# Projections of an attention stage as three products of rounded high and low parts, with wider score steps on VectorE

## The edit

From the second turn on, the products with `wq`, `wk` and `wv` in float32 become three products each in the rounded format (fp32r): high input with high weights, high input with low weights, low input with high weights. ScalarE rounds the input and GpSimd makes its low part; GpSimd splits the weights in the first turn, into the space of the second layer's split weights, which are now split in the last turn and the drain. The keys are projected once, two heads to a product, and the query heads are reordered, so that the two steps of a pair use the two halves of the partitions. The scores of a pair are made together, after both steps before have been subtracted, and each step's scores lie in two neighbouring banks that VectorE reads with one instruction of 1024 columns. Exponentials are issued later in ScalarE's order. The small product of context and gate weights leaves VectorE, and the normalised outputs `hc` and `zo` of the second stage are written with another VectorE instruction.

```diff
-    2: ([("q", 4, 0, 1), ("q", 4, 1, 1)], [("k", 2, 0, 1)]),
-    3: ([("out", 1, 0, 0)], [("k", 2, 1, 1)]),
+    2: ([("q", 4, 0, 1), ("q", 4, 1, 1)], [("k", 1, 0, 1)]),
+    3: ([("out", 1, 0, 0)], []),
...
-        banks = [ctx.enter_context(nc.psum_tensor(f"bank{i}", [P, 512], FP32)) for i in range(8)]
+        bank_pairs = [ctx.enter_context(nc.psum_tensor(f"bank{i}", [P, 2, 512], FP32)) for i in range(4)]
+        banks = [bank_pairs[i // 2][:, i % 2, :] for i in range(8)]
...
+        wq_high, wq_low = wqkv_high[LAYERS - 1][:, 0:2 * INNER], wqkv_low[LAYERS - 1][:, 0:2 * INNER]
+        wk_high, wk_low = (w[LAYERS - 1][:, 2 * INNER:2 * INNER + A_KV * A_HD] for w in (wqkv_high, wqkv_low))
+        wv_high, wv_low = (w[LAYERS - 1][:, 2 * INNER + A_KV * A_HD:3 * INNER] for w in (wqkv_high, wqkv_low))
...
+            def attention_weights_split(part):
+
+                whole, high, low = (
+                    (wq[:, 0:512], wq_high[:, 0:512], wq_low[:, 0:512]), (wq[:, 512:1024], wq_high[:, 512:1024], wq_low[:, 512:1024]),
+                    (wk[:, :, :].rearrange("p a n -> p (a n)"), wk_high, wk_low), (wv[:, :], wv_high, wv_low))[part]
+                nc.gpsimd.tensor_copy(high, whole).then_inc(a_rounded, 1)
+                pool.wait_ge(a_rounded, part + 1)
+                nc.gpsimd.tensor_tensor(out=low, in0=whole, in1=high.bitcast(FP32), op=ALU.subtract).then_inc(a_split, 1)
+
+            def low_input(b, p):
+
+                pool.wait_ge(h_rounded, b)
+                nc.gpsimd.tensor_tensor(out=fhT_low[p][:, :], in0=hT[:, :], in1=fhT_high[p][:, :].bitcast(FP32), op=ALU.subtract).then_inc(h_split, 1)
...
+                    if quarter == 1 and prepares(turn, p):
+                        low_input(PAIR * i + p + 1, (p + 1) % PAIR)
                     if exists(turn, s):
                         normalise_chunks(A_STEPS // A_GROUP * i + s // A_GROUP, s // A_GROUP)
+                    if turn == "first" and s < A_STEPS // 2:
+                        if s == 0:
+                            pool.wait_ge(qk_weights_in, 16 * N_QK_WEIGHTS)
+                            pool.wait_ge(a_weights_in, 16 * N_A_WEIGHTS)
+                        attention_weights_split(s // A_GROUP)
                     if turn == "first" and s >= A_STEPS // 2:
                         if s == A_STEPS // 2:
                             pool.wait_ge(weights_in, 16 * N_WEIGHTS)
                         if s < A_STEPS // 2 + A_GROUP * LAYERS:
                             rotary_tables_scaled((s - A_STEPS // 2) // A_GROUP)
-                    if isinstance(i, int) and i == 1 and s < A_GROUP * 3 * LAYERS:
-                        split_weights(*divmod(s // A_GROUP, 3))
+                    if isinstance(i, int) and i == 1 and s < A_GROUP * 3:
+                        split_weights(0, s // A_GROUP)
+                    if turn == "last" and s >= A_STEPS - 2 * A_GROUP:
+                        if s == A_STEPS - 2 * A_GROUP:
+                            pool.wait_ge(made["v"], BATCH)
+                        split_weights(LAYERS - 1, s // A_GROUP - A_STEPS // A_GROUP + 2)
+                    if turn == "drain" and s == 0:
+                        split_weights(LAYERS - 1, 2)
...
+            def rounded_input(b, p):
+
+                act.wait_ge(hT_set, b + 1)
+                nc.scalar.activation(fhT_high[p][:, :], hT[:, :], ACT.Copy).then_inc(h_rounded, 1)
...
+                    if exists(turn, s, A_GROUP):
+                        exponentials(n - 2, s - 2)
                     filled(p, A_FILLS[quarter][0][:1])
-                    if exists(turn, s, 1):
+                    if exists(turn, s, A_GROUP):
                         exponentials(n - 1, s - 1)
...
-                    if exists(turn, s):
-                        exponentials(n, s)
...
-            def gate_weights(b):
-                dve.wait_ge(read["xT"], b + 1)
-                wait(dve, made["gate"], b)
-                nc.vector.tensor_scalar(wk_ctx[:, :], wkgen[:, :], ctx_sum[:, 0:1], None, ALU.mult).then_inc(wk_ctx_set, 1)
...
+            def score_pair(s):
+
+                return bank_pairs[s % 2][:, :, :].rearrange("p b n -> p (b n)").rearrange("p (h c k) -> p h c k", h=A_REP, c=CHUNKS)
+
             def maximum(n, s):
 
                 dve.wait_ge(scored, n + 1)
-                for k in range(2):
-                    nc.vector.tensor_reduce(mx[s % 2][:, 2 * k:2 * k + 2, :],
-                                            banks[2 * (s % 2) + k][:, :].rearrange("p (h c k) -> p h c k", h=2, c=CHUNKS),
-                                            AX.X, ALU.max).then_inc(max_set, 1)
+                nc.vector.tensor_reduce(mx[s % 2][:, :, :], score_pair(s), AX.X, ALU.max).then_inc(max_set, 1)
 
             def subtracted(n, s):
 
                 wait(dve, wT_made, 2 * (n - E_RING) + 2)
-                for k in range(2):
-                    dve.wait_ge(max_set, 2 * n + k + 1)
-                    ins = nc.vector.tensor_tensor(
-                        E[s % E_RING][:, 2 * k:2 * k + 2, :, :],
-                        banks[2 * (s % 2) + k][:, :].rearrange("p (h c k) -> p h c k", h=2, c=CHUNKS),
-                        mx[s % 2][:, 2 * k:2 * k + 2, :].unsqueeze(3).broadcast_to([P, 2, CHUNKS, CHUNK]), ALU.subtract)
-                ins.then_inc(sub_done, 1)
+                dve.wait_ge(max_set, n + 1)
+                nc.vector.tensor_tensor(E[s % E_RING][:, :, :, :], score_pair(s),
+                                        mx[s % 2][:, :, :].unsqueeze(3).broadcast_to([P, A_REP, CHUNKS, CHUNK]),
+                                        ALU.subtract).then_inc(sub_done, 1)
...
                     if exists(turn, s, A_GROUP):
                         total_inverted(j - 1, 1 - r)
                     if exists(turn, s):
-                        subtracted(n, s)
+                        maximum(n + 1, s + 1)
                     if closes:
                         statistics(i, (s - OUT_LAG) // A_KV)
-                    if starts:
-                        gate_weights(1)
                     if exists(turn, s):
-                        maximum(n + 1, s + 1)
+                        subtracted(n, s)
+                    if exists(turn, s):
                         subtracted(n + 1, s + 1)
+                    if closes:
+                        aggregated(i, (s - OUT_LAG) // A_KV)
...
-                        ins = nc.vector.tensor_scalar(hc[par][:, tile, :], mn[par][:, tile, :], mmv[par][:, tile, 0:1],
-                                                      mrstd[par][:, 1, tile:tile + 1], ALU.subtract, ALU.mult)
+                        ins = nc.vector.scalar_tensor_tensor(hc[par][:, tile, :], mn[par][:, tile, :], mmv[par][:, tile, 0:1],
+                                                             mrstd[par][:, 1, tile:tile + 1].broadcast_to([P, DIM]), ALU.subtract, ALU.mult)
...
-                        ins = nc.vector.tensor_scalar(zo[par][:, tile, :], yo[par][:, tile, :], zmv[par][:, tile, 0:1],
-                                                      zrstd[par][:, 1, tile:tile + 1], ALU.subtract, ALU.mult)
+                        ins = nc.vector.scalar_tensor_tensor(zo[par][:, tile, :], yo[par][:, tile, :], zmv[par][:, tile, 0:1],
+                                                             zrstd[par][:, 1, tile:tile + 1].broadcast_to([P, DIM]), ALU.subtract, ALU.mult)
...
-                pe.wait_ge(wk_ctx_set, b + 1)
-                nc.tensor.matmul(banks[6 + A_BANKS.bank("gate", local, turn)][:, 0:KS], ones[:, :], wk_ctx[:, :],
+                pe.wait_ge(read["xT"], b + 1)
+                nc.tensor.matmul(banks[6 + A_BANKS.bank("gate", local, turn)][:, 0:KS], ctx_sum[:, 0:1].broadcast_to([P, P]), wkgen[:, :],
                                  start=True, stop=True).then_inc(made["gate"], 1)
+
+            def project_parts(kind, bank, p, m):
+
+                high, low = fhT_high[p], fhT_low[p]
+                w_high, w_low = {"q": (wq_high, wq_low), "k": (wk_high, wk_low), "v": (wv_high, wv_low)}[kind]
+                for k in range(2):
+                    for at, (h_part, w_part) in enumerate(((high, w_high), (high, w_low), (low, w_high))):
+                        if kind == "v":
+                            weights, moved = h_part[:, P * k:P * (k + 1)], w_part[:, :]
+                        else:
+                            col = P * (2 * m + k) if kind == "q" else P * k
+                            weights, moved = w_part[:, col:col + P], h_part[:, :]
+                        ins = nc.tensor.matmul(bank[:, 256 * k:256 * (k + 1)], weights, moved, start=(at == 0), stop=(at == 2))
+                return ins
 
             def project(kind, i, local, turn, m, b):
                 bank_free(pe, A_BANKS, read, kind, local, i, turn)
-                pe.wait_ge(hT_set, b + 1)
                 bank = banks[6 + A_BANKS.bank(kind, local, turn)]
+                if turn in ("pre", "first"):
+                    pe.wait_ge(hT_set, b + 1)
+                else:
```

(82 more changed lines are left out.)

## What the kernel has to compute

```python
def _dynamic_conv(x, ...):
    gate = sigmoid(x.mean(1) @ w_kgen.T + b_kgen).mean(1)
    return (depthwise_conv3(x, w_conv) + b_conv) * gate

def _fixed_split_attention(x, w_q, w_k, w_v, w_o):       # NH 16, NKV 4, HD 64, SPLIT 64
    q, k, v = x @ w_q.T, x @ w_k.T, x @ w_v.T             # heads split, k and v repeated
    scores = einsum('bhqd,bhckd->bhcqk', q, kc) * HD ** -0.5
    w = softmax(scores, axis=-1)                          # in each chunk of 64 keys
    chunk_out = einsum('bhcqk,bhckd->bhcqd', w, vc)
    sum_w = w.sum(-1)
    out = (chunk_out * sum_w).sum(chunks) / (sum_w.sum(chunks) + 1e-9)
    return out @ w_o.T

x = layernorm(x + attention(dynamic_conv(x)))
x = layernorm(x + ffn(x))       # two layers: local attention (8 heads, window 64) and a gated MLP
```

## The kernel as it stood

| what | value |
|---|---|
| time, median of 3 runs | 1279.57 us (1277.04 to 1281.58) |
| the profiled execution's own time, and its span | 1281.7 us, 1279.9 us |
| TensorE busy | 1182.8 us (92%) |
| VectorE busy | 1162.5 us (91%) |
| GpSimd busy | 1022.7 us (80%) |
| ScalarE busy | 950.8 us (74%) |
| granted clock of TensorE, mean | 0.983 |

### One profiled run, no edit

One profiled execution on the slowest core, in us unless ns is written; L12 is line 12 of the kernel. 1 busy time (PEld: TensorE's weight loads), 2 busy tenths in 40 slices (PEclk: granted clock), 3 DMA queues, 4 the chain that ended last, 5 costly groups with the idle time before them and its releaser, 6 DMA issues.

```text
span 1279.9 us, 37445 instructions
## 1 busy us (share of the span) xinstructions
PE 1182.8 (92%) x12480; PEld 988.3 (77%) x12480; DVE 1162.5 (91%) x2356; ACT 950.8 (74%) x1771; POOL 1022.7 (80%) x1286
## 2 busy tenths in 40 slices
PE   6899999999999999968899999999999888888885
PEld 4788888888888888866678788787877767777674
DVE  4999999999999999948989999999999999999973
ACT  4677777777777777656788888888888777776761
POOL 2689877777777777787999999999998988889851
PEclk8999999999999999989999999999999999999997
DMA  5100000000000000002112111112221121111110
GB/s 152 45 13 14 15 14 14 12 10 12 12 12 12 12 8 10 14 5 55 43 40 53 43 49 43 44 48 48 51 52 46 45 55 40 45 46 49 46 33 24
DMA packets 87054, 44.43 MB, mean 35 GB/s; under 512 B 43908, under 2 KB 79920, under 8 KB 86960
## 3 DMA queue, kind: packets, MB, share of 16 engines
q1 hardware_dynamic: 86960, 43.21, 13.1%
HBM read 20.12 MB, written 6.29 MB: 21 GB/s over the span
## 4 chain that ended last, share of the span: by engine, by line
DVE 31%; POOL 23%; issue 22%; PE 20%; ACT 1%; DVEq 1%; POOLq 1%; ACTq 0%
POOL probs L663 10%; DVE f_sum L1302 4%; DVE sums L1088 3%; PE bank L1546 3%; DVE qT L1187 3%; DVE probs L1105 3%; PE bank L1567 3%; PE bank L1528 3%; DVE norm_floor L1189 3%; PE bank L1606 3%; DVE qT L1186 2%; DVE mx L1096 2%; DVE uT L1219 2%; DVE fmx L1320 2%; POOL kT L715 2%
## 5 line engine op out<-in xcount | busy, mean ns | idle before, releaser
L663 POOL TENSOR_TENSOR probs<-probs,coef 128x1024 f32<-128x1024 f32 x128 | 240.9, 1903 | 5.0
L724 POOL TENSOR_TENSOR rnorm<-norm,halves 128x8 f32<-128x8 f32 x128 | 210.8, 1647 | 0.0
L715 POOL TENSOR_TENSOR kT<-qT 128x512 f32<-128x512 f32 x128 | 163.6, 1279 | 47.8 <-DVE qT L1187 46.6
L1096 DVE TENSOR_REDUCE mx<-bank 128x8 f32<-128x512 f32 x256 | 162.7, 677 | 9.9 <-PE bank L1427 9.9
L1105 DVE TENSOR_TENSOR probs<-bank,mx 128x512 f32<-128x512 f32 x256 | 161.9, 673 | 0.4 <-issue 0.3
L849 ACT ACTIVATE probs<-probs 128x1024 f32<-128x1024 f32 x128 | 135.2, 1056 | 34.8 <-DVE probs L1105 33.1
L1088 DVE TENSOR_REDUCE sums<-probs 128x16 f32<-128x1024 f32 x128 | 153.8, 1211 | 2.1 <-ACT probs L849 2.0
L1412 PE MATMUL bank<-ident,probs 128*128 128x128 f32 x1024 | 137.6, 278 | 8.2 <-ACT wT L843 5.7
L727 POOL TENSOR_TENSOR kT<-kT,rnorm 128x512 f32<-128x512 f32 x128 | 133.5, 1043 | 10.0
L843 ACT ACTIVATE wT<-bank 128x512 f32<-128x512 f32 x256 | 136.9, 588 | 0.4 <-PE bank L1412 0.4
L1412 PEld LDWEIGHTS bank<-ident,probs 128*128 128x128 f32 x1024 | 113.6, 141 | 24.6 <-issue 14.0
(11 more groups left out here) (134 smaller groups left out, 3056.7 us busy)
## 6 DMA issues: line engine op xcount, KB each, us to landing
probs<-f_v SPq DMA_DIRECT2D x96, 128.0 KB, 2.3
res<-stage_x SPq DMA_DIRECT2D x48, 128.0 KB, 3.6
xn<-in_x SPq DMA_DIRECT2D x16, 128.0 KB, 2.1
xr<-in_x SPq DMA_DIRECT2D x16, 128.0 KB, 2.1
stage_x<-xo SPq DMA_DIRECT2D x32, 64.0 KB, 1.6
hn<-stage_x SPq DMA_DIRECT2D x32, 64.0 KB
mn<-mid SPq DMA_DIRECT2D x64, 32.0 KB
stage_x<-yo SPq DMA_DIRECT2D x16, 128.0 KB, 2.2
```

What stands on the lines that cost most here:

```text
L663: nc.gpsimd.tensor_tensor(out=e[:, :, :, :], in0=e[:, :, :, :], in1=coef[r % 2][:, 2, A_REP * at:A_REP * (at + 1), :].unsqueeze(3).broadca ...
L715: nc.gpsimd.tensor_tensor(out=qk[m][:, :, :], in0=on_self[m % 2][:, :, :], in1=on_partner[m % 2][:, :, :], op=ALU.add).then_inc(added, 1)
L724: nc.gpsimd.tensor_tensor(out=rnorm[:, at], in0=norm2[:, at], in1=halves[:, 0:F_HEADS], op=ALU.pow).then_inc(rnorm_set, 1)
L1096: nc.vector.tensor_reduce(mx[s % 2][:, 2 * k:2 * k + 2, :], banks[2 * (s % 2) + k][:, :].rearrange("p (h c k) -> p h c k", h=2, c=CHUNKS), ...
```

## Expected

The prediction took VectorE and TensorE as both full in the first stage, VectorE alone in the last layer. Its terms, 16 + 26 - 6 = 36 us, gave 1244 us, range 1222 to 1268.

## Measured

Slower: a run takes 7.2% more time than it did.

The changed kernel takes 1371.43 us (median of 4 runs, 1369.7 to 1371.63) where the kernel before takes 1279.65 us beside it: a ratio of 1.0719, with a 95% interval of 1.07 to 1.0737. It is 92 us slower; 36 us faster had been forecast. The profiled execution spans 1369.8 us, and TensorE's mean granted clock falls from 0.983 to 0.956.

The account below looks back on a forecast made before the run.

Parts of the forecast that it names:

- the step of the prediction that failed: First stage, TensorE: three rounded products in place of one float32 product should cost it about the same.
- The first stage's gain: Steady first stage: wider maximum and subtraction, no gate product, half the key products; 0.25 us a pair, 64 pairs, 16 us.
- The strongest way to the other side: First stage: three weight loads lengthen TensorE's pair by 0.8 us, `zo` keeps its wait; about 1330 us; slower 0.07.
- The last layer's 26 us: Last layer, VectorE: new `zo` instruction escapes a wait for GpSimd, 1.0 us 32 times; up to 26 of 32 us gained.
- The passage between the stages: Last turn and drain: GpSimd splits second layer's weights, three pieces about 2 us each, TensorE waiting; 6 us lost.

## Afterwards

### Why the prediction was wrong

**The main cause.** From the second turn on, three rounded products take the place of one float32 product, and TensorE waits ahead of them for the low part of the next sequence's input, which GpSimd makes behind 3.8 us of scaling and the closing statistics in its own order. TensorE waits 64.1 us for it in all, 4.9 us on average for each of 13 sequences, and so the kernel became slower. Moving that one instruction of 0.73 us ahead of the scaling brought the kernel from 1371.43 to 1281.01 us; keeping the products in float32, so that nobody waits for a low part, brought it to 1285.22 us. So the wait is shown to be the loss. This is the step of the prediction that failed: it set the three products at about the cost of the one they replace, and counted the low part that they wait for nowhere. GpSimd was busy 73% of the steady first stage before (204.83 of 280 us), and its new instruction stood in the sum at nothing. An engine with idle time still answers late when the result stands behind other work in its queue.

**How 4.9 us became 7.** With that instruction moved ahead a sequence takes 32.1 us, in the changed kernel 39.0. The wait is 4.9 of these 6.9 us. Most of the rest is TensorE's clock: after the wait shown here it ran at half speed, a granted clock of 0.50 (1.2 GHz) over 4.3 us, where the same work without a wait ahead of it, 18 us later, shows 1.00 (2.4 GHz). The twelve products that follow took 2.70 us there and 1.51 us at full clock, and the eight transposes behind them 1.91 and 1.03 us, as these lines of the timeline of TensorE show (the line of 306.46 is the next scores):

```profile
300.64 0.55 PE L1422 MATMUL bank<-fhT_high,wqkv_high 128*128 128x256 f32 x1 [4.72 <-POOL fhT_low L635]
...
303.34 1.91 PE L1463 MATMUL bank<-ident,probs 128*128 128x128 f32 x8
...
306.46 2.09 PE L1479 MATMUL bank<-kT,qT 64*128 64x256 f32 x16
...
318.73 0.36 PE L1422 MATMUL bank<-fhT_high,wqkv_high 128*128 128x256 f32 x1
...
320.24 1.03 PE L1463 MATMUL bank<-ident,probs 128*128 128x128 f32 x8
```

From 300.64 to 303.34 and from 318.73 to 320.24 lie the twelve products. This is one of the two longest of the 13: from the first product behind the wait to the next scores it took 5.82 us, and 4.45 to 5.82 us over the 13 waits, 5.06 us on average, where the same work takes 3.39 us in the trace with the low part made early. So the half clock costs about 1.7 us a sequence on average, and with the wait that is 6.6 of the 6.9 us; what the last 0.3 are is not shown. The Trainium skill, "TensorE: Matmul & The Clock Gate", section "What's actually happening", says that the clock follows how busy TensorE has lately been; the trace agrees, with 0.50 right after an idle time of 4.7 us. The wait spread to VectorE as well, since ScalarE reads the products out between the two exponentials of a pair: VectorE stood 72.8 us for exponentials, and 7.6 us with the low part made early. 13 sequences at 6.9 us are 90 us, and the first stage of the changed kernel is 89.0 us longer than with the low part early.

**The first stage's gain came near its forecast, in part by luck, and was buried.** Wider maximum and subtraction, half the key products and the pairing of the scores were forecast to give 16 us net. With the low part made early, and so the wait removed, the first stage takes 511.9 us against 525.4 before: 13.5 us. But 4.7 of them come with the rounded products, which the prediction took to cost about as much as the float32 ones: with float32 products the stage takes 516.6 us, a gain of 8.8. The instructions cost what was read from the sum of the same width (1.20 and 1.17 us against a forecast of 1.20), and with the wait removed VectorE waited for scores and exponentials only 6.5 us in 280.

**The strongest way to the other side had the right sign and, in its main part, the wrong mechanism.** It was that three products with three weight loads lengthen TensorE's pairs by 0.8 us, while `zo` keeps its wait, which would give about 1330 us. The second half came true; the first did not. At full clock the products follow each other every 0.12 us, so that three take about 0.35 us, where one float32 product took two records of 0.24 us. With the wait gone the rounded products gave a first stage 4.7 us shorter than the float32 ones.

**The last layer's 26 us did not come.** The normalised output `zo` took 1288 ns on VectorE where other operations of its size take 278. The prediction read the excess as a wait for GpSimd, and assumed that the new instruction escapes it. It does not: it takes 1301 ns in the mean in the last layer, 1369 in the median. The timeline of two in a row, on VectorE:

```profile
1156.18 2.72 DVE L1293 SCALAR_TENSOR_TENSOR zo<-yo,zmv,zrstd 128x128 f32<-128x128 f32 x2
```

and GpSimd beside them:

```profile
1156.20 1.26 POOL L794 TENSOR_TENSOR probs<-probs,f_rsum 128x640 f32<-128x640 f32 x1
1157.41 1.34 POOL L744 TENSOR_TENSOR kT<-qT 128x512 f32<-128x512 f32 x1
```

The two end about where GpSimd's two do (1158.90 and 1158.75 us). Where the kernel runs out and GpSimd has nothing to do beside it (idle for 8.26 us before 1346.76), two in a row of the same instruction take 0.60 us together, as two of the old one did there (0.59 us):

```profile
1342.69 0.60 DVE L1293 SCALAR_TENSOR_TENSOR zo<-yo,zmv,zrstd 128x128 f32<-128x128 f32 x2
```

```profile
1346.76 0.20 POOL L777 TENSOR_TENSOR mrstd<-mmv,eps 128x2 f32<-128x2 f32 x1 [8.26 <-DVE mmv L1237]
```

So the reading of the excess as a wait beside GpSimd's work fits both kernels; that the new form escapes it was wrong. The Trainium skill, "SBUF — State Buffer", section "SBUF: two separate sides", says that VectorE and GpSimd share a port pair as an exclusive lock, which a VectorE operation needs in a two-port mode, or with two inputs from SBUF beside a GpSimd operation that reads SBUF. By that the new instruction, whose second input is a broadcast scalar in SBUF, can wait for GpSimd as the old one did, and the trace agrees with its 1369 ns. One thing speaks against a lock for the whole of any GpSimd operation: `hc`, written by the same instruction, took 340 to 346 ns in the last layer, at 1172.43 us beside a narrow power operation of GpSimd that lasted 1.65 us. The cause of the wait is read from the traces and was not tested by itself. Its price was bounded by a run: with `zo` written by ScalarE, scaled but without the subtraction of the mean, and VectorE rid of the whole operation, the changed kernel gained 14.1 us, not 26. GpSimd and TensorE are then as busy as VectorE (184.5 and 187.7 against 184.8 of 200 us), which is the likely reason, but was not tested. So this step failed in its assumption, and by that run in its size as well.

**The passage between the stages cost 14 us, not 6.** Priced was GpSimd's own time for splitting the second layer's weights in three pieces, about 2 us each, with TensorE waiting (measured: 0.61 us for the copy and 1.27 us for the subtraction). Not priced was what stands ahead of the pieces in GpSimd's order. TensorE, which waits at the drain's start for all pieces though it needs only the first layer's there, was ready at 620.3 us; GpSimd scaled exponentials twice (3.76 us each) and ended the last piece at 636.6. That is a wait of 16.4 us. With the low part made early and that wait confined to the first layer's pieces the passage fell from 44.4 to 35.0 us, and the kernel from 1281.01 to 1271.86 us.

The sum as the traces' spans give it: 13.5 us won in the first stage, 89.0 lost there to the wait, 14.1 lost in the passage, 1.4 in the second stage and 1.7 won behind it. With 0.6 us more before the first sum, that is the 89.9 us between the two spans.

### What to carry to other kernels

When a change makes one engine feed another, ask where in the feeder's order the work stands and what runs ahead of it then, not whether the feeder has idle time. Here an instruction of 0.73 us in the wrong place cost 90 us in 13 waits, and moving it ahead of the scaling took that loss away. The same holds for a wait on a count: wait for the pieces that are needed now, as the 16.4 us at the drain's start show.

An operation that takes four times what its size explains should be laid beside the other engine's timeline before its replacement is counted as a gain: what both forms need may be what they wait for.

### What the runs showed of the hardware that had not been expected

A repeated wait of 4.7 to 4.9 us on TensorE (the first of the 13 was 6.7), in a loop that kept it full otherwise, brought its granted clock to 0.50 for some microseconds each time, and so added about 1.7 us to each wait on average, 1.1 to 2.4. VectorE's operation on `zo` took 1.13 to 1.38 us in the old form and 0.81 to 1.45 us in the new one beside GpSimd's wide operations, and 0.34 us (as `hc`) beside a narrow one that lasts longer.
